# Reordering the set-up stage of a four-layer graph network kernel

## What was changed

Only the set-up stage is touched; the loop is the same, and so is what is computed. Instructions are put in another order on PE, ACT and DVE, and three set-up products go to other PSUM banks:

- PE: `row_products` (the two row sums of W2 with gamma and beta) moves from behind both score products S to behind the second query-key product, with gamma's product first. `column_sums` moves ahead of the first transposes of the probabilities (PT), and `w3_transposes` and `gate_sums` ahead of the queries and keys of group 1.
- ACT: the mask rows move behind all four query-key copies and the copy of `bw_bc`; the high parts of w2t go ahead of the exponentials, the others forward as well.
- DVE: centring W2 and the low parts of w2t go ahead of the first row maximum, centring W3 between the two maxima, centring Wk ahead of the normalisations (`norm_`), `gate_vectors` and the low part of W_out ahead of the low part of xT0 of group 1; `deg_` moves back.
- New waits on PE: for the adjT copy ahead of beta's product, COPY_BW ahead of S(0, 1), `set_wkc` ahead of PT(0, 0), `set_wjc` ahead of W(0, 0). One is dropped: `act_qk` 3 ahead of S(0, 0), which S waits for itself.

```diff
--- before.py
+++ after.py
@@ -290,9 +290,9 @@
                            wv[1][:, c].rearrange("p (h d) -> p h d", h=HEADS), None, (ld_wqkv, 16)))
 
 
-        SET_W2T, SET_MASK, SET_W1, SET_BW, SET_CM, SET_WK, SET_W3, SET_WJ = 1, 2, 3, 4, 5, 6, 7, 8
+        SET_W2T, SET_MASK, SET_W1, SET_CM, SET_BW, SET_WK, SET_W3, SET_WJ = 1, 2, 3, 4, 5, 6, 7, 8
         COPY_W2T, COPY_MASK, COPY_BW = 1, 2, 3
-        bank_w2T, bank_mask, bank_w1, bank_cm, bank_bw, bank_wk01, bank_wk2, bank_w3, bank_wj = 2, 5, (1, 7), 5, 1, 7, 5, (1, 7), 3
+        bank_w2T, bank_mask, bank_w1, bank_cm, bank_bw, bank_wk01, bank_wk2, bank_w3, bank_wj = 2, 5, (1, 7), 5, 6, 1, 5, (1, 7), 5
         QK_DONE, V_DONE = DC, 2 * DC
         for c in range(DC):
             splits.append((PS[:, bank_w1[c], :], w1t[0][:, c], w1t[1][:, c], 0.5, (set_pe, SET_W1)))
@@ -446,11 +446,12 @@
                 pe.wait_ge(set_copy, COPY_MASK)
                 pe.wait_ge(set_beta, 2)
                 for k in range(HC):
-                    last = pe.matmul(PS[:, bank_bw, 0:D], beta_bc[:, k, :], w2T_raw[:, k, :],
+                    last = pe.matmul(PS[:, bank_cm, 0:D], gamma_bc[:, k, :], w2T_raw[:, k, :],
                                      start=(k == 0), stop=(k == HC - 1))
                 last.then_inc(set_pe, 1)
+                pe.wait_ge(act_adjT, 1)
                 for k in range(HC):
-                    last = pe.matmul(PS[:, bank_cm, 0:D], gamma_bc[:, k, :], w2T_raw[:, k, :],
+                    last = pe.matmul(PS[:, bank_bw, 0:D], beta_bc[:, k, :], w2T_raw[:, k, :],
                                      start=(k == 0), stop=(k == HC - 1))
                 last.then_inc(set_pe, 1)
 
@@ -767,37 +768,37 @@
                 qk_(0, 0)
                 pe.wait_ge(dve_xT0, 1)
                 qk_(0, 1)
+                row_products()
                 pe.wait_ge(set_copy, COPY_W2T)
                 qk_(0, 2)
                 pe.wait_ge(act_qk, 2)
                 qk_(0, 3)
                 pe.wait_ge(set_hi, V_DONE)
                 pe.wait_ge(set_lo, V_DONE)
-                pe.wait_ge(act_qk, 3)
                 S_(0, 0)
                 pe.wait_ge(set_hi, W1_DONE)
                 pe.wait_ge(set_lo, W1_DONE)
+                pe.wait_ge(set_copy, COPY_BW)
                 S_(0, 1)
-                row_products()
                 v_(0, 0)
                 v_(0, 1)
-                pe.wait_ge(set_copy, COPY_BW)
+                column_sums()
+                pe.wait_ge(set_wkc, 4)
                 PT_(0, 0)
                 pe.wait_ge(act_v, 2)
                 xT0_(1)
                 PV_(0, 0)
-                column_sums()
+                w3_transposes()
+                gate_sums()
                 qk_(1, 0)
                 qk_(1, 1)
                 PT_(0, 1)
-                pe.wait_ge(set_wkc, 4)
-                w3_transposes()
                 pe.wait_ge(set_hi, WOUT_DONE)
                 pe.wait_ge(set_lo, WOUT_DONE)
+                pe.wait_ge(set_wjc, 1)
                 W_(0, 0)
                 PV_(0, 1)
                 W_(0, 1)
-                gate_sums()
                 AT_(0)
                 adjT_(1)
                 pe.wait_ge(dve_y0, 2)
@@ -1078,32 +1079,32 @@
                 adjT_(0)
                 qk_(0, 0)
                 qk_(0, 1)
+                qk_(0, 2)
+                qk_(0, 3)
+                move(bw_bc[:], PS[:, bank_bw, 0:D], SET_BW)
                 act.wait_ge(pool_const, 10)
                 mask_(0)
-                qk_(0, 2)
-                qk_(0, 3)
                 gate_(0)
+                high(W1_DONE, W2_DONE)
                 exp_(0, 0)
-                move(bw_bc[:], PS[:, bank_bw, 0:D], SET_BW)
                 exp_(0, 1)
+                high(W2_DONE, WOUT_DONE)
                 v_(0, 0)
                 v_(0, 1)
-                high(W1_DONE, W2_DONE)
-                high(W2_DONE, WOUT_DONE)
+                high(WOUT_DONE, WK_DONE)
                 PT_(0, 0)
                 xT0_(1)
                 OT_(0, 0)
-                high(WOUT_DONE, WK_DONE)
+                high(WK_DONE, W3_DONE)
                 carry(0)
+                PT_(0, 1)
                 qk_(1, 0)
-                PT_(0, 1)
-                qk_(1, 1)
-                high(WK_DONE, W3_DONE)
                 BHT_(0)
                 OT_(0, 1)
+                qk_(1, 1)
+                high(W3_DONE, N_SPLITS)
                 x1_(0, 0)
                 AT_(0)
-                high(W3_DONE, N_SPLITS)
                 x1_(0, 1)
                 ax_(0, 0)
                 ax_(0, 1)
@@ -1616,14 +1617,16 @@
                 low(QK_DONE, V_DONE)
                 rows()
                 low(V_DONE, W1_DONE)
+                centre()
                 dve.wait_ge(set_copy, COPY_MASK)
                 incidence()
                 Dsum_(0)
                 cnt_()
-                deg_()
+                low(W1_DONE, W2_DONE)
                 max_(0)
+                centre_w3()
                 max_(1)
-                centre()
+                centre_wk()
                 rl_(0, 0)
                 rl_(0, 1)
                 norm_(0, 0)
@@ -1632,24 +1635,22 @@
                 rl_(1, 0)
                 norm_(1, 0)
                 norm_(1, 1)
-                centre_w3()
+                gate_vectors()
+                low(W2_DONE, WOUT_DONE)
                 front(1)[1]()
                 fOT_(0)
-                low(W1_DONE, W2_DONE)
-                low(W2_DONE, WOUT_DONE)
-                centre_wk()
-                gate_vectors()
+                centre_gates()
+                low(WK_DONE, W3_DONE)
                 Be0_()
                 Be_()
-                fOT_(1)
                 y0_(0)
                 Dsum_(1)
                 bn0_(0)
-                low(WK_DONE, W3_DONE)
+                fOT_(1)
                 Dn0_()
                 mv0_(0)
+                deg_()
                 y0_(1)
-                centre_gates()
                 bn0_(1)
                 low(W3_DONE, N_SPLITS)
                 mv0_(1)
```

## The program it belongs to

```python
# L0: attention with 8 heads of 64; softmax*0.33 + 0.33*adj + 0.33*exp(-adj)
qkv = x @ W_qkv;  dots = q @ k.T / 8
out = (softmax(dots)*0.33 + 0.33*adj + 0.33*exp(-adj)) @ v @ W_out + b_out
# L1: hypergraph convolution twice, with relu and a layer norm (gamma, beta) between
h = layer_norm(relu(Dn * (H @ (Be * (H.T @ (x @ W1.T)))) + b1), gamma, beta)
y = Dn * (H @ (Be * (H.T @ (h @ W2.T)))) + b2 + x
# L2: three hops of graph attention, weights Wk[0..2], gate vectors from Wv, aw, bv, ab
H = relu(sum_k Xk @ Wk[k] + bk[k]),  X(k+1) = transition @ Xk
# L3: relu(concat(x, adj @ x / deg) @ W3.T)
```

## Baseline

| | |
|---|---|
| time, median of 3 runs | 1295.05 us (1294.83 to 1296.07) |
| profiled execution: its own time / its span | 1294.83 us / 1292.9 us |
| TensorE (PE) busy | 1248.1 us, 97% |
| VectorE (DVE) busy | 1068.0 us, 83% |
| ScalarE (ACT) busy | 970.2 us, 75% |
| GpSimd (POOL) busy | 477.8 us, 37% |
| PE in the chain that ended last | 93% |
| first group of the loop starts on PE (L494) | 60.12 us |

### Its profile

One profiled execution on the slowest core, in us unless ns is written; L12 is line 12 of the kernel. 1 busy time (PEld: TensorE's weight loads), 2 busy tenths in 40 slices (PEclk: granted clock), 3 DMA queues, 4 the chain that ended last, 5 costly groups with the idle time before them and its releaser, 6 DMA issues.

```text
span 1292.9 us, 32910 instructions
## 1 busy us (share of the span) xinstructions
PE 1248.1 (97%) x9589; PEld 1111.8 (86%) x9589; DVE 1068.0 (83%) x3399; ACT 970.2 (75%) x2806; POOL 477.8 (37%) x1126
## 2 busy tenths in 40 slices
PE   6799999999999999999999999999999999999995
PEld 5688888988888888888888888898888898888874
DVE  3788888888888898888898888898888888888885
ACT  5477877777877777877777777777787777787773
POOL 3223434333444333443333343333343433344432
PEclk9899999999999999999999999999999999999998
DMA  6000000000000000000000100000001000000000
GB/s 214 17 3 27 26 25 25 8 23 20 25 25 25 16 17 18 25 25 25 24 9 17 25 25 25 25 8 17 25 25 25 25 8 23 20 25 25 17 9 9
DMA packets 44293, 32.52 MB, mean 25 GB/s; under 512 B 8176, under 2 KB 43120, under 8 KB 44272
## 3 DMA queue, kind: packets, MB, share of 16 engines
q1 hardware_dynamic: 42688, 31.47, 8.4%
q0 software_dynamic: 176, 0.52, 0.2%
q10 hardware_dynamic: 1408, 0.27, 0.1%
HBM read 23.87 MB, written 8.39 MB: 25 GB/s over the span
## 4 chain that ended last, share of the span: by engine, by line
PE 93%; DVE 3%; ACT 1%; issue 1%; DMA 1%; POOL 0%; SPq 0%; DVEq 0%; POOLq 0%; ACTq 0%
PE PS L405 15%; PE PS L406 15%; PE PS L409 15%; PE PS L494 5%; PE PS L548 5%; PE PS L495 5%; PE PS L498 5%; PE PS L528 4%; PE PS L538 4%; PE PS L584 3%; PE PS L568 2%; PE PS L598 2%; PE PS L520 2%; DVE ysb L1447 1%; PE PS L611 1%; PE PS L604 1%
## 5 line engine op out<-in xcount | busy, mean ns | idle before, releaser
L1722 POOL TENSOR_TENSOR rs<-mv,eps_c 128x1 f32<-128x1 f32 x256 | 61.5, 240 | 583.4 <-DVE mv L1208 581.6
L1726 POOL TENSOR_TENSOR rs<-rs,mhalf 128x1 f32<-128x1 f32 x320 | 175.7, 549 | 25.4
L891 ACT ACTIVATE prob<-PS,neg_max 128x128 f32<-128x128 f32 x512 | 179.1, 411 | 1.8 <-DVE neg_max L1272 1.8
L1285 DVE SCALAR_TENSOR_TENSOR prob<-prob,rl,gate 128x128 f32<-128x128 f32 x512 | 145.3, 346 | 1.5
L494 PE MATMUL PS<-xT_hi,wqk_hi 128*128 128x256 f32 x512 | 141.5, 298 | 0.0
L495 PE MATMUL PS<-xT_hi,wqk_lo 128*128 128x256 f32 x512 | 135.1, 285 | 0.0
L891 ACT ACTIVATION_READ_ACCUMULATOR prob<-PS,neg_max 128x1 f32 x512 | 129.4, 253 | 0.0
L1319 DVE SCALAR_TENSOR_TENSOR hid<-PS,Dn,b_bc 128x512 f32<-128x512 f32 x64 | 48.1, 751 | 85.8 <-PE PS L409 85.8
L498 PE MATMUL PS<-xT_lo,wqk_hi 128*128 128x256 f32 x512 | 103.7, 284 | 0.0
L494 PEld LDWEIGHTS PS<-xT_hi,wqk_hi 128*128 128x128 f32 x512 | 98.6, 192 | 5.2 <-issue 5.0
L495 PEld LDWEIGHTS PS<-xT_hi,wqk_lo 128*128 128x128 f32 x512 | 99.0, 193 | 0.0
(11 more groups left out here) (225 smaller groups left out, 4227.5 us busy)
## 6 DMA issues: line engine op xcount, KB each, us to landing
xin<-in_x_dram SPq DMA_DIRECT2D x32, 256.0 KB, 2.7
out_dram<-xout SPq DMA_DIRECT2D x32, 256.0 KB, 2.2
adj_in<-in_adj_dram SPq DMA_DIRECT2D x32, 128.0 KB, 2.1
wrow<-in_adj_dram SPq DMA_DIRECT2D x32, 128.0 KB, 4.5
wqkv_raw<-in_L_gnn_W_qkv_dram SPq DMA_DIRECT2D x1, 1536.0 KB, 7.7
w_raw<-in_L_gnn_W_dram SPq DMA_DIRECT2D x3, 512.0 KB, 11.2
mask_bc<-in_nodemask_dram SPq DMA_DIRECT2D x32, 32.0 KB, 2.9
wk_raw<-in_L_gnn_Wk_dram SPq DMA_DIRECT2D x3, 256.0 KB, 9.0
```

The lines of the kernel that those rows point to most:

```text
L891: last = act.activation(prob[:, t, h, :], PS[:, bank, k * P:(k + 1) * P], ACT.Exp, bias=neg_max[:, t, h:h + 1], accum_out=row_sum[:, t, h: ...
L1285: last = dve.scalar_tensor_tensor(prob[:, t, h, :], prob[:, t, h, :], rl[:, t, h:h + 1], gate[:, t], ALU.mult, ALU.add)
L1726: return pool.tensor_tensor(rs[:, n, g, 1:2], rs[:, n, g, 0:1], mhalf[:], ALU.pow)
```

## Forecast, written ahead of the run

The prediction took the loop to be bound by PE, so set-up changes carry through one for one: +6.7 us for the later second W product, -3.4 us for the tail, sum +3.3 us. Forecast 1298.2 us, range 1294.5 to 1301.5.

## Timing with the edit

Slower: a run takes 0.64% more time than it did.

| | before | after |
|---|---|---|
| time, median (lowest to highest) | 1295.48 us (1294.83 to 1296.07) | 1303.13 us (1301.95 to 1304.45) |
| profiled execution: its own time / span | 1294.83 / 1292.9 us | 1303.38 / 1301.4 us |
| PE busy | 1248.1 us, 97% | 1253.8 us, 96% |
| DVE busy | 1068.0 us, 83% | 1074.4 us, 83% |

The ratio is 1.0064, 95% interval 1.0051 to 1.0077: 0.64% or 8.3 us slower. It takes in thirteen executions of the kernel after, with a mean of 1303.8 us; the two medians in the table, of four executions each, lie 7.7 us apart. The time lies above the forecast range. No work was added, yet DVE was busy 6.4 us longer.

A forecast was written before the change was run, and what follows sets the result against it.

The forecast's parts named there:

- Direction: Whole kernel: slower by over 0.2% at chance 0.57, within 0.2% at 0.30, faster by over 0.2% at 0.13.
- the loop carries the set-up's loss on one for one: Loop: bound by PE, so what the set-up gains or loses up to its last product reaches the end unchanged.
- The scores start at 30.4 us instead of 24.9: PE in the set-up: row products and late mask rows delay the scores from 24.9 to about 30.4 us.
- with the old durations: Set-up: the forecast traced the new order giving each instruction the length it had in the kernel before.
- VectorE's normalisations were to start near 40.7 us: DVE in the set-up: normalisation starts near 40.7 us instead of 32.9, 7.8 us later.
- The operand for the next group's queries and keys: DVE in the set-up: low part of xT0 of group 1, slipping from 40.1 to about 50.5 us; PE waits for it.
- The second W product at 57.7 us: PE in the set-up: this product starts around 57.7 us instead of 51.0, a loss of 6.7 us.
- The tail from that product to the last of the set-up: PE, second W product to last set-up product: about 5 us instead of 8.2, giving back about 3.4 us.
- The half clock at the loop's start: PE ahead of the loop: clock 0.50 over 4 us, costing about 2 us before, assumed to recur; might vanish or strike earlier.
- The order alone at +3.3 us: Set-up: sum of the later second W product, +6.7 us, and the shorter tail, -3.4 us.

The follow-up runs named there:

- the run with every edit together: Changed kernel with GpSimd's gate products and low parts of Wk moved, xT0's low part back ahead, mask rows back: 1295.91 us, ratio 1.0000 to the kernel before.

## Review

### Why the time rose by 8.3 us where 3 us were forecast

The main cause is that VectorE is held up while GpSimd works, which the forecast did not have. The new order put VectorE's low parts of w2t beside GpSimd's gate sum and gate products, and its last normalisations under GpSimd's low parts of Wk. The first took 4.47 us instead of 1.42, the second 5.23 instead of 2.19, 6.1 us in all on a chain that was VectorE's alone from 31.5 to 55.4 us. With GpSimd's instructions moved to other moments and nothing else touched, the kernel was 0.21% slower than before instead of 0.64%. With the low parts of Wk alone held back it was 0.36% slower, and its profile shows the loop starting 3.5 us earlier. The same collision put into the old kernel by one wait took the same 5.23 us for 2.19 and made it 0.34% slower. By the ratios, moving GpSimd's work gave back 5.6 of the 8.3 us (0.43%). By the traces, with a different start of one execution taken out, it gave back about 4.3 of 8.5. Of these 4.3, 3.1 us are VectorE's chain itself, and about 1.2 went with TensorE's clock. That clock returned to full by 52 us instead of past 60, and was lower again at the loop's start. So half or more of the loss comes with the overlap, and the share that reached the time through the clock was not isolated.

In the changed kernel, instructions of VectorE with two operands in SBUF waited (eight normalisations of 350 ns median, 1368 ns at most), while the maximum over PSUM (1.21 us) and a reduction over one SBUF operand (1.21 us) kept their length under the same GpSimd work. The Trainium skill, "SBUF — State Buffer", section "Who interferes with whom", states this rule: a VectorE instruction with two SBUF inputs contends with a GpSimd instruction that reads SBUF, one with at most one SBUF input, outside the 2-port perf modes, does not. The same section counts copy and tensor_scalar among the operations that can enter such a mode. The trace agrees with the rule: the low parts of w2t (1.42 to 4.47 us), the normalisations (2.19 to 5.23) and, in the run with GpSimd's work moved, the tiny sum of the gate vectors (0.16 to 0.84) all have two such operands. The exception matters too. In the run with every edit together a TENSOR_SCALAR and a COPY, with one tensor operand each, took 1.18 and 1.25 us beside GpSimd's gate products, against 0.29 and 0.16 us with GpSimd idle. No run shows which mode these two were in.

Point by point:

- Direction, and that the loop carries the set-up's loss on one for one: right. The loop's first W1 product came 8.7 us later, and the span grew by 8.5 us.
- The scores start at 30.4 us instead of 24.9: right, 30.43. With the mask rows put back ahead of the last copies the scores started 2.5 us earlier and the kernel took 1301.6 us.
- The new order was followed "with the old durations": this step failed. VectorE's normalisations were to start near 40.7 us and came at 42.91; those of the second graph ended at 50.5 us, where the forecast's durations give 45.5. The operand for the next group's queries and keys was forecast for 50.5 us and came at 54.68. A duration is that of an instruction in its surroundings: the low parts of w2t had measured 1.42 us because GpSimd was idle then. The reverse happened too, the tiny sum in the gate vectors took 0.88 us before and 0.16 us after.
- The second W product at 57.7 us: it came at 64.81, 7.1 us later than forecast. 4.2 us is the late operand; 2.9 us lies between the operand and the product. There PE ran at half clock (granted 0.50) almost throughout: its queries, keys and transposes took from 55.4 to 61.4 us, against 3.3 us for the same products in the run with GpSimd moved, which had the full clock.
- The tail from that product to the last of the set-up, 5 us instead of 8.2: right, 5.4. The forecast's sum took 3.4 us for this gain where its own two figures give 3.2; it measured 2.9.
- The half clock at the loop's start was assumed to recur: it did not, and struck earlier, which the forecast had named as possible. The loop's first products up to W1 took 2.95 us instead of 4.77, 1.8 us given back, against some 2.7 us lost at half clock earlier. So the clock's low stretch moved, with a net cost near 1 us, an estimate from these rows. I did not isolate the clock by a run of its own.
- The order alone at +3.3 us: borne out in size, in part by luck. With GpSimd's work moved 0.21% was left, 2.7 us, with an interval from 1.4 to 4.0 us. But that run still had the low parts of w2t at 2.29 us instead of 1.42, and its profiled execution shows the loop's first W1 product about 4.4 us late, with the start taken out. That its largest part was the operand put behind the gate vectors was wrong: with that put back the kernel went only from 0.21% to 0.16% slower, within the intervals, as PE was held by its own transposes by then. With the mask rows back as well it was level with before (1.0000). No single move was shown to hold this remainder. In that last run GpSimd's moved products stretched two other VectorE instructions by 2.0 us together, and the scores started 0.9 us later by it.

### What to carry to other kernels

When work is reordered on one engine, lay the new timeline of VectorE and GpSimd side by side and look at operands: here 3.85 us of GpSimd's work beside VectorE instructions with two SBUF operands cost VectorE 3.04 us, although GpSimd is busy only 37% of the time. A copy and a TENSOR_SCALAR of one operand were stretched too, so these are worth a look as well, also when GpSimd's work is moved out of the way to a new place. One added wait on GpSimd gave back 0.28% here, close to half of the loss. And a duration read off the old trace holds only for the old neighbours: check what ran beside it before it goes into a sum.

### What the runs showed of the hardware

- GpSimd lost little in the same overlap: its two gate products took 2.89 us beside VectorE's low parts and 2.53 us beside little else, its low parts of Wk 3.85 us beside the normalisations and 3.75 us beside reductions. VectorE's two groups lost 6.1 us in the same overlaps.
- PE's granted clock fell to 0.50 after the 4.19 us wait at 40 to 44 us and stayed there until about 61 us. Before it rose, PE had been busy for 3.66 of the 4 us from 48 us, for 2.50 of those from 52 and for all 4 from 56.
- Executions of one kernel spread over 4 us here (1295.3 to 1299.5 us with GpSimd moved). The profiles differ in whether PE has the full clock at 16 us. The two that had it started the scores 1.6 and 1.9 us earlier than the changed kernel's; how far this makes the spread was not measured.
